# Expert steps begun inside the routing of a mixture of experts, with the projection and hash work beside them in finer pieces

### What does this kernel compute?

```
# first layer: mixture of experts, 8 experts, top 2, capacity 512
logits = xt @ wg                              # xt: 2048 x 128
topv, topi = top_k(softmax(logits), 2);  topv /= sum(topv)
pos   = place of the token in the expert's queue (cumsum over all tokens, first choices first)
gate  = topv * (pos < capacity)
h     = relu(x @ w1[e] + b1[e])               # 128 -> 512
y     = h @ w2[e] + b2[e]                     # 512 -> 128
out   = sum over the two experts of gate * y
x     = layernorm(x + out)
# second layer: attention over hashed keys
qk = x @ qk_w.T + qk_b;  v = x @ v_w.T + v_b  # 16 heads of 8
norms, max over tokens, bits hq, hk = (hash of q, hash of scaled k) >= 0
scores = qk.qk / sqrt(8) + (0 if bits agree else -10000)
```

### What was edited?

Logits move from bank 6 to bank 5 and are computed chunk by chunk, between the transposes. The hidden layers of steps 0 and 1 are issued inside the routing, ahead of the counting matmuls. The low parts of the tokens and of step 0's hidden layer are laid into VectorE's routing chain, two of the token chunks ahead of the last norm. The gates' transposes and the bias come later: the first bias in step 2 on TensorE, the others in steps 4 to 6. The projection's weights are turned in step 8 and not in step 4, and most projection and hash pieces move by half a step; `bits_last` and `prepare` are cut in two. Arithmetic is unchanged.

```diff
                     dve.wait_ge(rs_ready, c - 1)
                 nc.vector.tensor_scalar(vare[:, c % 2, :], mv[:, c % 2, :, 1], LN_EPS, None, ALU.add).then_inc(vare_ready, 1)
             if phase == 5:
+                if c == NC - 1:
+                    beside_last(dve)
                 dve.wait_ge(rs_ready, c + 1)
...
             nc.scalar.activation(g.xh[:, cols], tr_bank(c), ACT.Copy).then_inc(xh_ready, 1)
-        following.begin_scalar(act)
+        following.hidden_scalar(act, 0)
+        following.hidden_scalar(act, 1)
         act.wait_ge(gap_ready, 1)
         nc.scalar.activation(egap[:, :], gap[:, :], ACT.Exp).then_inc(egap_ready, 1)
 
+    def low_tokens(dve, c):
+        cols = slice(c * CH, (c + 1) * CH)
+        dve.wait_ge(xh_ready, c + 1)
+        nc.vector.tensor_tensor(g.xl[:, cols], xT[:, cols], g.xh[:, cols], ALU.subtract).then_inc(xl_ready, 1)
+
+    def low_first(dve):
+        low_tokens(dve, 0)
+        low_tokens(dve, 1)
+
     def vector(dve):
         link = chain(dve, dve_step)
-        for c in range(NC):
-            cols = slice(c * CH, (c + 1) * CH)
-            dve.wait_ge(xh_ready, c + 1)
-            nc.vector.tensor_tensor(g.xl[:, cols], xT[:, cols], g.xh[:, cols], ALU.subtract).then_inc(xl_ready, 1)
         dve.wait_ge(consts_ready, 6)
-        dve.wait_ge(logit_ready, 1)
+        dve.wait_ge(logit_ready, NC)
         link(nc.vector.tensor_copy(logit[:, :, :], logit_ps))
         src = logit
@@ -661,9 +669,13 @@
                 link(nc.vector.scalar_tensor_tensor(out=rest[:, :, :], in0=oh, scalar=-3e38, in1=logit[:, :, :],
                                                     op0=ALU.mult, op1=ALU.add))
                 src = rest
+                following.low_vector(dve, 0, range(2))
         nc.vector.tensor_tensor(gap[:, :], top[:, 1, :], top[:, 0, :], ALU.subtract).then_inc(gap_ready, 1)
 
         dve.sem_inc(onehot_ready, 1)
+        following.low_vector(dve, 0, range(2, HC))
+        low_tokens(dve, 2)
+        low_tokens(dve, 3)
         dve.wait_ge(counts_ready, 1)
         flat = lambda buf: buf[:, :, :, :].rearrange("p e k t -> p (e k t)")
...
@@ -697,19 +709,35 @@
             for i in range(TPC):
                 last = nc.tensor.transpose(tr_bank(c)[:, i * P:(i + 1) * P], g.x0[:, c * TPC + i, :], g.ident[:, :])
             last.then_inc(turned, 1)
-        pe.wait_ge(w_in, 32)
-        for t in range(NT):
-            pe.wait_ge(xT_ready, t // TPC + 1)
-            last = nc.tensor.matmul(logit_ps[:, t, :], xT[:, t * P:(t + 1) * P], w_g[:, :], start=True, stop=True)
-        last.then_inc(logit_ready, 1)
+
+        def logits(c):
+            if c == 0:
+                pe.wait_ge(w_in, 32)
+                pe.wait_ge(before.val_used, NC - 1)
+            pe.wait_ge(xT_ready, c + 1)
+            for t in range(c * TPC, (c + 1) * TPC):
+                last = nc.tensor.matmul(logit_ps[:, t, :], xT[:, t * P:(t + 1) * P], w_g[:, :], start=True, stop=True)
+            last.then_inc(logit_ready, 1)
+
+        turn(0)
+        turn(1)
+        logits(0)
+        logits(1)
+        turn(2)
         pe.wait_ge(xl_ready, 1)
-        following.begin_tensor(pe)
+        following.hidden_tensor(pe, 0, range(1))
+        logits(2)
+        turn(3)
+        following.hidden_tensor(pe, 0, range(1, 2))
+        logits(3)
+        following.hidden_tensor(pe, 0, range(2, HC))
+        following.hidden_tensor(pe, 1, range(HC))
         pe.wait_ge(consts_ready, 6)
         pe.wait_ge(onehot_ready, 1)
+        pe.wait_ge(before.val_used, NC)
         oh = onehot[:, :, :, :].rearrange("p e k t -> p (e k t)")
         nc.tensor.matmul(within_ps, upper[:, :], oh, start=True, stop=True)
         nc.tensor.matmul(total_ps, ones[:, :], oh, start=True, stop=True).then_inc(counts_ready, 1)
...
     def beside_tensor(pe, q, part):
-        if part == 0 and q == 0:
+        if (q, part) == (1, 1):
             turn_gate(pe, 0)
-        if part == 1 and q < NC:
-            bias(pe, q)
-            if q < NC - 1:
-                turn_gate(pe, q + 1)
+        if (q, part) == (2, 0):
+            bias(pe, 0)
+        if part == 1 and 4 <= q < NC + 3:
+            bias(pe, q - 3)
+        if part == 1 and 3 <= q < NC + 2:
+            turn_gate(pe, q - 2)
 
     def beside_scalar(act, q, part):
-        if part == 0 and q == 0:
+        if (q, part) == (1, 0):
             take_gate(act, 0)
-        if part == 1 and q < NC - 1:
-            take_gate(act, q + 1)
+        if part == 1 and 3 <= q < NC + 2:
+            take_gate(act, q - 2)
 
     def beside_vector(dve, q, part):
-        if part == 0 and q < NC:
-            take_bias(dve, q)
-
+        if (q, part) == (0, 0):
+            take_bias(dve, 0)
+        if part == 0 and 5 <= q < NC + 4:
+            take_bias(dve, q - 4)
+
...
@@ -835,6 +865,8 @@
 
     def hidden_scalar(act, q):
         e = q % E
+        if q == 0:
+            act.wait_ge(g.cols_ready, 1)
         if q >= 2:
             act.wait_ge(out_ready, q - 1)
...
                 for c in range(CPB):
-                    if (q, part) == ((c + 1) * E + 2, 0):
+                    if (q, part) == ((c + 1) * E + 1, 1):
                         pj.take_x(act, c, pb[:, 6, :])
...
             pb = g.pb
-            cm.vector(dve)
+            cm.vector(dve, ro.low_first)
             ro.vector(dve)
 
             def beside(dve, q, part):
                 ro.beside_vector(dve, q, part)
-                if part == 0:
-                    return
-                if q == 5:
+                if (q, part) == (8, 1):
                     pj.take_weights(dve, pb[:, 6, :], pb[:, 7, :])
                 for c in range(CPB + 1):
                     q0 = (c + 1) * E
-                    if q == q0 - 1:
+                    if (q, part) == (q0 - 1, 1):
                         dve.wait_ge(ex.out_used, q + 1)
                         pj.stats(dve, c)
-                    if q == q0:
+                    if (q, part) == (q0, 1):
                         pj.norm(dve, c)
                     if c == CPB:
                         continue
-                    if q == q0 + 3:
+                    if (q, part) == (q0 + 2, 1):
                         pj.take_qkv(dve, c, 0, pb[:, 7, :])
-                    if q == q0 + 4:
+                    if (q, part) == (q0 + 3, 1):
                         pj.take_qkv(dve, c, 1, pb[:, 6, :])
-                    if q == q0 + 5:
+                    if (q, part) == (q0 + 4, 1):
                         pj.reduce_terms(dve, c)
-                if q == 2 * E + 5:
+                if (q, part) == (2 * E + 5, 0):
                     pj.longest_tokens(dve, 0)
-                if q == 2 * E + 6:
+                if (q, part) == (2 * E + 6, 1):
                     pj.longest_heads(dve, 0, pb[:, 7, :])
-                if q == 3 * E:
+                if (q, part) == (3 * E, 0):
                     pj.scales(dve, 0)
-                if q == 3 * E + 1:
+                if (q, part) == (3 * E + 1, 0):
                     pj.take_scales(dve, 0, pb[:, 7, :])
+                if (q, part) == (3 * E + 1, 1):
                     pj.bits_first(dve, 0)
-                if q == 3 * E + 2:
+                if (q, part) == (3 * E + 2, 0):
+                    pj.bits_mid(dve, 0)
+                if (q, part) == (3 * E + 2, 1):
                     pj.bits_last(dve, 0)
-                if q == 3 * E + 3:
+                if (q, part) == (3 * E + 3, 1):
                     pj.lift(dve, 0, pb[:, 7, :])
-                if q == 3 * E + 4:
-                    pr.prepare(dve, 0)
-                if q == 3 * E + 5:
+                if (q, part) == (3 * E + 4, 0):
+                    pr.prepare_first(dve, 0)
+                if (q, part) == (3 * E + 4, 1):
+                    pr.prepare_last(dve, 0)
+                if (q, part) == (3 * E + 6, 0):
                     pr.take_q(dve, 0, 0, pb[:, 6, :])
                     pr.take_k(dve, 0, 0, pb[:, 7, :])
-                if q == 3 * E + 6:
+                if (q, part) == (3 * E + 7, 0):
                     pr.take_q(dve, 0, 1, pb[:, 6, :])
...
                 ro.beside_tensor(pe, q, part)
-                if (q, part) == (4, 1):
+                if (q, part) == (8, 0):
                     pe.wait_ge(ro.bias_used, NC)
                     pe.wait_ge(ro.gT_ready, NC)
                     pj.turn_weights(pe, pb[:, 6, :], pb[:, 7, :])
                 for c in range(CPB):
                     q0 = (c + 1) * E
-                    if (q, part) == (q0 + 1, 1):
+                    if (q, part) == (q0 + 1, 0):
                         pj.turn_x(pe, c, pb[:, 6, :])
-                    if (q, part) == (q0 + 3, 0):
+                    if (q, part) == (q0 + 2, 0):
                         pj.qkv(pe, c, 0, pb[:, 7, :])
-                    if (q, part) == (q0 + 3, 1):
+                    if (q, part) == (q0 + 2, 1):
                         pj.qkv(pe, c, 1, pb[:, 6, :])
-                if (q, part) == (2 * E + 6, 0):
```

(87 more changed lines are left out.)

### Where does the old version spend its time?

How to read it: one execution, slowest core, us unless ns; L and a number is a source line. 1 busy time by engine, 2 the same in 40 slices (tenths; PEclk the granted TensorE clock), 3 DMA queues, 4 the chain that set the end, 5 groups by cost and what they waited for, 6 DMA issues and landing times.

```text
span 881.4 us, 15125 instructions
## 1 busy us (share of the span) xinstructions
PE 752.0 (85%) x5283; PEld 376.0 (43%) x5283; DVE 560.0 (64%) x1186; ACT 598.9 (68%) x929; POOL 73.8 (8%) x75
## 2 busy tenths in 40 slices
PE   3541686899999989798998699888999999999996
PEld 1211465577777666332232122222444444444442
DVE  1998697667787898534554223342766777776775
ACT  5322432578898886799998799999565555565553
POOL 2415314000010100100000000000000000000000
PEclk9665797799999999999999799999999999999999
DMA  7000000000000000211011101000000000000000
GB/s 236 16 0 27 1 1 7 0 1 2 2 1 2 2 1 1 73 36 37 1 37 36 39 1 38 1 1 1 1 0 1 1 12 1 1 13 1 1 13 13
DMA packets 18108, 14.49 MB, mean 16 GB/s; under 512 B 1094, under 2 KB 14841, under 8 KB 18041
## 3 DMA queue, kind: packets, MB, share of 16 engines
q1 hardware_dynamic: 18040, 13.60, 5.2%
HBM read 12.55 MB, written 1.05 MB: 15 GB/s over the span
## 4 chain that ended last, share of the span: by engine, by line
PE 32%; ACT 14%; issue 10%; DVE 3%; POOL 0%; DVEq 0%; POOLq 0%; ACTq 0%
ACT ex_scores L1643 13%; PE pb L2117 13%; PE pb L2103 7%; PE pb L1781 5%; PE pb L1755 3%; PE pb L1383 2%; DVE fd_hl L2050 1%; PE pb L1739 1%; PE pb L1275 1%; DVE fd_stats L1937 0%; DVE moe L2042 0%; ACT ex_scores L2019 0%; DVE moe L1947 0%; DVE w1l L1672 0%; DVE x L1666 0%
## 5 line engine op out<-in xcount | busy, mean ns | idle before, releaser
L1643 ACT ACTIVATE ex_scores<-pb 128x1024 f32<-128x1024 f32 x256 | 239.0, 1066 | 20.1 <-PE pb L1755 18.0
L2019 ACT ACTIVATE ex_scores<-pb 128x512 f32<-128x512 f32 x128 | 76.4, 597 | 107.0 <-PE pb L2117 107.0
L1781 PE MATMUL pb<-ex_scores,va 128*32 128x512 f32 x1024 | 137.7, 611 | 0.4 <-ACT ex_scores L1643 0.4
L2057 DVE SCALAR_TENSOR_TENSOR ex_scores<-pb,ex_scores 128x512 f32<-128x512 f32 x128 | 88.5, 691 | 74.1 <-PE pb L2117 60.8
L846 ACT ACTIVATE h<-pb,cols 128x512 f32<-128x512 f32 x128 | 89.6, 700 | 40.1 <-issue 17.4
L864 DVE TENSOR_TENSOR hl<-h,hh 128x512 f16<-128x512 f32 x128 | 87.4, 706 | 32.4 <-ACT hh L847 31.5
L2117 PE MATMUL pb<-xh,w1h 128*128 128x512 f16 x256 | 97.0, 379 | 0.0
L2117 PE MATMUL pb<-xl,w1h 128*128 128x512 f16 x256 | 97.0, 379 | 0.0
L2117 PE MATMUL pb<-xh,w1l 128*128 128x512 f16 x256 | 97.0, 379 | 0.0
L1755 PE MATMUL pb<-qT,kT 32*128 32x512 f32 x512 | 66.1, 504 | 30.3 <-ACT ex_scores L1643 22.7
L821 PE MATMUL pb<-w0h,hh 128*128 128x128 f16 x512 | 89.7, 222 | 2.2 <-DVE hl L864 2.2
(11 more groups left out here) (268 smaller groups left out, 1085.0 us busy)
## 6 DMA issues: line engine op xcount, KB each, us to landing
raw<-in_L_ffn_w_dram SPq DMA_DIRECT2D x16, 256.0 KB, 5.7
at_raw<-in_L_ffn_Wg_dram SPq DMA_DIRECT2D x8, 256.0 KB, 2.7
at_raw<-in_L_ffn_Wu_dram SPq DMA_DIRECT2D x8, 256.0 KB, 3.2
at_raw<-in_L_ffn_Wd_dram SPq DMA_DIRECT2D x8, 256.0 KB, 3.9
x<-in_L_attn_x_dram SPq DMA_DIRECT2D x4, 256.0 KB, 3.2
out_dram<-moe SPq DMA_DIRECT2D x4, 256.0 KB, 2.3
w_k<-in_L_attn_W_key_dram SPq DMA_DIRECT2D x1, 256.0 KB, 2.8
w_v<-in_L_attn_W_value_dram SPq DMA_DIRECT2D x1, 256.0 KB, 3.2
```

The costliest lines, as they stand in the source:

```text
L1643: nc.scalar.activation(ex[:, u % EXB, 2 * pair:2 * pair + 2, :], slot(n), ACT.Exp).then_inc(exp_done, 1)
L1781: last = nc.tensor.matmul(pv_bank(half)[h * AUG:(h + 1) * AUG, :], va[:, G % 2, kt, h, :], ex[:, u % EXB, h, :], start=(kt == 0), stop=(kt ...
L2057: nc.vector.scalar_tensor_tensor(out=h32[:, k % 2, :], in0=up_ps(k), scalar=1.0 / W_SCALE, in1=silu[:, k % 2, :], op0=ALU.mult, op1=ALU.mu ...
```

### What were the times without the change?

| what | before |
|---|---|
| time, median of 3 runs | 883.46 us (883.13 to 883.49) |
| profiled execution | 883.16 us |
| its span | 881.4 us |
| TensorE busy | 752.0 us (85%) |
| TensorE weight load busy | 376.0 us (43%) |
| VectorE busy | 560.0 us (64%) |
| ScalarE busy | 598.9 us (68%) |
| mean granted TensorE clock | 0.94 |

### What was predicted before the run?

TensorE was taken to set the pace from the first output block at 166 us to the last step. Sum 2.9 - 1 + 4 - 1, about 5 us faster: 878.6 us, likely between 874.5 and 883.0 us.

### Did it help?

The edit cost 0.88% of the run time.

| what | before | after |
|---|---|---|
| median | 883.52 us (883.13 to 886.06, 6 runs) | 892.44 us (889.54 to 894.16, 6 runs) |
| ratio to before | 1 | 1.0088, 95% interval 1.0072 to 1.0103 |
| span of the profiled execution | 881.4 us | 890.5 us |
| mean granted TensorE clock | 0.94 | 0.932 |

The page of the changed kernel; of its 40 slices (22.3 us each) the rows of TensorE and of its granted clock are shown.

A forecast was written before the change was run, and what follows sets the result against it.

The forecast's parts named there:

- the deferred biases: By the third output block, one bias and two gate transposes fewer are done on TensorE, about 2 us of work.
- the later pieces: Projection and hash: half a step more distance or smaller pieces return 4 us of TensorE's 5.4 us of waits.
- The early start: Routing: logits per chunk bring the first output block to 158 us, 8 us earlier; most is given back, net 2.9 us.
- a hole of about 5 us: TensorE ahead of the third output block: new idle time while VectorE stands at the first bias, then forms four low parts.
- 1 us was set: Start of the expert steps: about 1 us lost if the hole ahead of the third output block lowers the clock.
- 2.9 - 1 forecast: Start of the expert steps: net gain of 2.9 us by the third output block, less about 1 us for the clock.
- 1 us where the weights stand ahead of the first norm: Projection weights share VectorE's part with the first norm, ahead of an earlier transpose: 1 us lost.
- the forecast's way to a slower time: Bias behind two steps stalls VectorE, then ScalarE; low clock through two blocks; half-step pieces ahead of output adds: 886 us.

### Why was the prediction wrong?

The prediction said about 5 us faster, 878.6 us, and the kernel became 8.9 us slower by the medians (883.52 to 892.44 us), 7.8 us by the ratio. It read the start of the expert steps nearly right; it failed where it put the deferred biases at nothing beyond their own work, in steps 5 to 7, and where it had the later pieces win 4 us.

**The main cause** is the bias ring, a circle of waits between three engines, which the prediction did not see. It asked of the later biases only that they were about 2 us of TensorE work put off; it did not ask what each of them waits for in its new place. One PSUM bank (the place that TensorE writes a bias to) serves all biases, so the bias of a chunk waits for VectorE's add of the chunk before. The change put that add behind the low parts of the next hidden layer (which VectorE forms only when ScalarE has written that layer), and the bias ahead of the hidden layer after it, so that TensorE, ScalarE and VectorE took turns. The output block of step 8 started 32.7 us behind that of step 4, where it had been 22.1 us; 4.1 us of that are the moved biases and transposes, 6.5 us are lost. Of those the waits, with the time to the next instruction, are 1.83 and 1.27 us, and matmuls and transposes at the lower clock behind them 3.35 us, by the lengths of their blocks against those at full clock. With nothing changed but the place of VectorE's three bias adds, ahead of the low parts, the stretch took 26.4 us and the kernel 885.15 us; with the biases moved half a step later on TensorE it took 884.99 us. Either edit returns 6 us or more of the 7.8 (0.0075 and 0.0068 of 884 us).

VectorE could not take the add out of turn while its low parts waited for ScalarE. This is what the Trainium skill says in "PSUM — Partial Sum Buffer", section "Engine vs sequencer instructions": the queues of VectorE and ScalarE are strictly first in, first out. The trace agrees: the bias was computed from 193.9 to 195.1 us, and its add began at 201.71 us, right behind the last low part of 201.09 us.

**The early start.** It was to bring the first output block to 158 us and the third to 178 us, with a hole of about 5 us ahead of it. Measured: 158.64 us, 177.48 us, and a gap of 4.35 us between the bias's end and the third block, all of it a wait for VectorE. Right in mechanism and nearly in size. That third block then ran at the lower clock, 5.09 us in place of 2.7, so the clock took 2.4 us where 1 us was set. By the output block of step 4 the changed kernel was 5.5 us ahead, counted from the first routing transpose; with 4.1 us of work put off by that point (2 us at the third block, as the prediction counted), 1.4 us remain of the 2.9 - 1 forecast (178 against 182.8 us less 2 us is 2.8, not 2.9). With the bias ring removed and the finer pieces put back, so that only the new order of the routing with the later biases and weights was left, the kernel took 884.13 us, 0.9999 of before: the gain is too small to be seen in the time.

**The later pieces** were to give 4 us of TensorE's waits back, less 1 us where the weights stand ahead of the first norm. The 1 us came out in size by luck: TensorE waits 1.1 us in all ahead of the two turns of the tokens, but not because of the weights. With the finer projection and hash pieces alone, the weights left in step 4, it waits the same 1.1 us there; with the pieces put back and the weights in step 8 it waits for VectorE there no more. The turns wait because they were moved up. The 4 us were wrong. The waits for the sides (2.1 us before), the longest norms (1.9), the bits (1.4) and the scales (1.0) were 6.4 us together; after, those of the same pieces are 8.0 us (2.2 for the sides, 1.7 for the bits, 1.6 for the longest norms, 1.4 for the scales, 1.1 ahead of the token transposes). The wait for the first pair of sides is gone, but the second pair now waits 2.2 us for `kT`; the others stayed within half a microsecond. The failing step was to take half a step as distance in time. A step's extra work has two places, part 0 ahead of its output and part 1 behind it. On VectorE part 0 comes behind four low parts of the hidden layer, which come off ScalarE at its pace, 1.15 us apart; here the copies of the first pair, moved from part 1 of one step to part 0 of the next:

```profile
355.60 0.69 DVE L892 TENSOR_TENSOR hl<-h,hh 128x512 f16<-128x512 f32 x1 [0.46 <-ACT hh L879]
356.21 0.68 DVE L1426 CAST qT<-pb 128x512 fp32r<-128x512 f32 x1
356.81 0.68 DVE L1430 CAST kT<-pb 128x512 fp32r<-128x512 f32 x1
```

TensorE's turn of the second pair uses the two PSUM banks that these copies empty. TensorE reaches it as soon as its output block is through, and goes on only when `kT` is copied:

```profile
357.55 0.33 PE L1434 MATMUL pb<-ident,qs 128*128 128x128 f32 x1 [2.17 <-DVE kT L1430]
```

Copies and turn were both put half a step later, and a wait came of it where none was. For the longest norms and the scales both were put half a step earlier: VectorE's piece passed one output add (1.12 us), TensorE's reader a whole hidden layer (2.59 us). A piece in part 0 of VectorE is thus ready hardly sooner than one in part 1 of the same step. From the output block of step 8 to ScalarE's first attention scores the kernel before took 137.95 us and the changed one 139.71 us. With the finer pieces alone, on the old routing, the same stretch took 139.7 us and the kernel 886.83 us, 0.34% or 3.0 us more than before. Its profiled execution was one of the shortest (884.62 us) and shows 1.7 us in this stretch; the rest was not located. The six longest of its ten runs, all above 886.4 us, had a mean granted clock of 0.932 to 0.936, the four shortest 0.938 to 0.944.

**The sum.** In the two profiled executions, 881.4 and 890.5 us: 0.5 us ahead of the routing, -5.5 us up to the output block of step 4, +10.6 us from there to that of step 8, +1.8 us to the first scores, +1.7 us behind them. In the first 20 us of attention the granted clock was 0.83, against 0.91 before, where no instruction was changed; whether that is the whole of the last 1.7 us stays open. The range given ended at 883.0 us; the forecast's way to a slower time named a bias that stalls VectorE, but the first and not the later three, and stopped at 886 us.

### What carries over to other kernels?

When work is moved to another place in an engine's program, write down for each piece what it waits for and what stands ahead of that on the other engine, above all for buffers with one copy: a piece that waits for its predecessor's reader closes a ring, and the period of the ring sets the pace. Work put off is no gain, so compare two traces at points where the same work is done. A slot in program order is no time: if a queue's next entries wait for a slower engine, half a slot earlier may be nearly the same moment.

### What did the runs show of the hardware that was not expected?

Gaps of 1 to 2 us on TensorE cost more than themselves when the clock falls behind them, and the same gap does not always bring it down. In the kernel before, TensorE waited 1.91 us for the longest norms; busy times and clock of the stretch behind it:

```profile
298.00:308.00 10.00, 9.53 (x116) 7.34 (x117) 7.68 (x19) 6.73 (x12) 0.54 (x1) 1.00 0.01 2
```

In the kernel with the biases half a step later and the pieces put back the wait at the same place was the same (the profiled execution is the longest of its ten, 887.76 us):

```profile
298.23 0.28 PE L1310 MATMUL pb<-ident,pj_mx 128*16 128x128 f32 x1 [1.92 <-DVE pj_mx L1218]
```

But the clock in the same stretch was not:

```profile
298.00:308.00 10.00, 9.77 (x110) 8.20 (x111) 6.40 (x16) 5.63 (x11) 0.54 (x1) 0.83 0.01 2
```

In these rows 1.00 is the higher level, 2.4 GHz, and 0.83 a mix of it with 1.2 GHz. The Trainium skill, "TensorE: Matmul & The Clock Gate", section "A second HAM failure mode: psum-queue depth-cycling", says that frequent short idle times between groups of matmuls can make the clock swing between its levels. These rows show the clock fall behind a single gap; that frequent ones do it is not shown here. With the biases half a step later the time went from 882.27 us, at a mean granted clock of 0.946, to 887.65 us, at 0.937. That the gaps make this spread is likely and not shown.
